# Later weight chunks and earlier row transposes at the start of a routed expert loop

**Trace summary.** One profiled execution on the slowest core, in us unless ns is written; L12 is line 12 of the kernel. 1 busy time (PEld: TensorE's weight loads), 2 busy tenths in 40 slices (PEclk: granted clock), 3 DMA queues, 4 the chain that ended last, 5 costly groups with the idle time before them and its releaser, 6 DMA issues.

```text
span 537.9 us, 10864 instructions
## 1 busy us (share of the span) xinstructions
PE 514.0 (96%) x3668; PEld 439.0 (82%) x3668; DVE 323.5 (60%) x924; ACT 174.0 (32%) x495; POOL 283.3 (53%) x301
## 2 busy tenths in 40 slices
PE   8888999999999998999999999999989999999986
PEld 7876887888777897989999999999967778776655
DVE  5864444444446798987576786789866634343342
ACT  4201222222324534344333443434344322222220
POOL 0035666665433766567565455556553477665320
PEclk9779999999999999999999999999999999999999
DMA  7979998688383223222224122322269285796347
GB/s 212 336 214 314 332 353 317 208 296 278 104 296 102 87 70 99 60 60 78 61 71 126 41 79 70 98 60 60 69 197 333 55 317 152 255 299 216 119 177 258
DMA packets 55516, 93.23 MB, mean 173 GB/s; under 512 B 7456, under 2 KB 38176, under 8 KB 55456
## 3 DMA queue, kind: packets, MB, share of 16 engines
q1 hardware_dynamic: 46240, 71.49, 41.1%
q0 software_dynamic: 6912, 18.88, 10.7%
q10 hardware_dynamic: 2304, 2.10, 1.1%
HBM read 79.86 MB, written 12.58 MB: 172 GB/s over the span
## 4 chain that ended last, share of the span: by engine, by line
PE 77%; DVE 8%; DMA 6%; issue 4%; POOL 3%; ACT 1%; SPq 1%; POOLq 0%; DVEq 0%
PE bank L1625 12%; PE bank L1620 9%; PE bank L1752 9%; PE bank L1806 7%; PE bank L1646 6%; PE bank L1644 6%; PE bank L1788 4%; PE bank L1763 4%; PE bank L1794 3%; PE bank L1572 3%; PE bank L1774 3%; DMA v_all<-z_dram 2%; PE bank L1452 2%; DMA decay_all<-xn_dram,ids 2%; PE bank L1634 2%
## 5 line engine op out<-in xcount | busy, mean ns | idle before, releaser
L597 POOL DMA_INDIRECT decay_all<-xn_dram,ids x72 | 69.8, 970 | 85.7 <-PE bank L1572 37.5
L608 POOL DMA_INDIRECT z_dram<-probs_all,dest x72 | 70.6, 980 | 46.8 <-ACT probs_all L840 32.3
L674 POOL TENSOR_TENSOR shared<-shared 128x512 f32<-128x512 f32 x39 | 50.2, 1287 | 43.0 <-DVE shared L1344 43.0
L1625 PE MATMUL bank<-w_ch_sb,oT_all 128*128 128x256 f32 x256 | 67.8, 387 | 0.0
L1752 PE MATMUL bank<-split_sb 128*128 128x512 f32 x240 | 64.4, 404 | 0.3 <-POOL split_sb L646 0.3
L832 ACT ACTIVATE rot<-bank 128x224 f32<-128x224 f32 x72 | 25.8, 358 | 113.5 <-PE bank L1625 113.5
L1620 PE MATMUL bank<-w_exp_sb,oT_all 128*128 128x192 f32 (+1 forms) x336 | 53.2, 330 | 2.9 <-ACT oT_all L802 1.8
L1806 PE MATMUL bank<-split_sb 128*128 128x256 f32 x384 | 53.7, 289 | 1.0 <-DVE split_sb L1366 1.0
L1625 PEld LDWEIGHTS bank<-w_ch_sb,oT_all 128*128 128x128 f32 x256 | 45.8, 190 | 8.9 <-issue 5.6
L1233 DVE TENSOR_TENSOR rot<-rot,bank 128x96 f32<-128x96 f32 x72 | 17.8, 247 | 55.2 <-ACT rot L832 55.1
L1806 PEld LDWEIGHTS bank<-split_sb 128*128 128x128 f32 x384 | 47.9, 190 | 1.7 <-POOL split_sb L575 1.5
(11 more groups left out here) (233 smaller groups left out, 1037.3 us busy)
## 6 DMA issues: line engine op xcount, KB each, us to landing
shared<-w_up_piece SPq DMA_DIRECT2D x32, 448.0 KB, 5.4
w_exp_sb<-w_exp SPq DMA_DIRECT2D x32, 384.0 KB, 5.9
shared<-w_down_piece SPq DMA_DIRECT2D x32, 256.0 KB
w_ch_sb<-w_ch SPq DMA_DIRECT2D x16, 384.0 KB, 6.1
shared<-z_dram SPq DMA_DIRECT2D x8, 512.0 KB, 5.6
wq_all<-wq SPq DMA_DIRECT2D x32, 128.0 KB, 2.1
decay_all<-decay SPq DMA_DIRECT2D x32, 128.0 KB, 2.2
wo_all<-wo SPq DMA_DIRECT2D x32, 128.0 KB, 2.1
```

Of the source, the lines that this page charges most:

```text
L597: pool.indirect_dma_start(out=xg[s], out_offset=None, in_=rows, in_offset=bass.IndirectOffsetOnAxis(ap=ids[late(t)][:, SEQ[l][t]:SEQ[l][t] ...
L608: pool.indirect_dma_start(out=z_dram[l][:, :], out_offset=bass.IndirectOffsetOnAxis(ap=dest[late(t)][:, SEQ[l][t]:SEQ[l][t] + 1], axis=0), ...
L674: nc.gpsimd.tensor_tensor(dst, rope_a[r % 2], rope_b[r % 2], ALU.add).then_inc(roped, 1)
L1625: ins = nc.tensor.matmul(h2[rows, :, MI:WI], xgT[s][:, k, rows], up_c[:, k * 2 * CI:(k + 1) * 2 * CI].rearrange("p (a n) -> p a n", a=2), ...
```

**Starting point.**

| what | value |
|---|---|
| time, median of 3 runs | 537.99 us (536.57 to 539.64) |
| the profiled execution: time, span | 539.82 us, 537.9 us |
| TensorE (PE) busy | 514.0 us, 96% of the span |
| its weight loads (PEld) | 439.0 us, 82% |
| VectorE (DVE), ScalarE (ACT), GpSimd (POOL) busy | 60%, 32%, 53% |
| chain of waits that ended last | PE 77%, DVE 8%, DMA 6%, issue 4%, POOL 3% |
| loop one's gathers 0 to 3 are issued at | 34.57, 35.99, 37.26, 38.51 us |
| loop one, 46 to 60 us | PE busy 14.00 of 14.00 us, DMA share 1.04 |

**Computes.**

```python
def _moe(x2d, Wg, Wu, Wd, cw):
    g = jnp.einsum('th,ehi->eti', x2d, Wg)
    u = jnp.einsum('th,ehi->eti', x2d, Wu)
    a = jax.nn.silu(g) * u * cw.T[:, :, None]
    return jnp.einsum('eti,eih->th', a, Wd)
...
large = _moe(x, Wg, Wu, Wd, cw_large)      # 32 experts, inner width 96, top 4 per token
small = _moe(x, cWg, cWu, cWd, cw_small)   # 16 chunk experts, inner width 128, one per two experts
return (large + SMALL_SCALE * small).reshape(B, S, H)
...
x = x + 0.5 * _L0_ffn_ref(_layernorm(x, axis=-1), ...)
x = x + _L0_attn_ref(_layernorm(x, axis=-1), ...)
x = x + 0.5 * _L0_ffn_ref(_layernorm(x, axis=-1), ...)
```

**Change tried.** Chunks 7 to 15 of loop one's weights all wait for the fourth gather (`XG` is 4); before, chunks 7 to 12 waited for the first gather, and 13 to 15 for the second to fourth. The row transposes of tiles 1 and 2 are issued between the expert's and the chunk expert's up matmuls of the tile ahead, instead of after them.

```diff
             for c in range(NCH):
                 if c >= NCH - BEHIND:
-                    sp.wait_ge(xg_ready[0][max(0, c - (NCH - XG))], 16)
+                    sp.wait_ge(xg_ready[0][XG - 1], 16)
                     sp.wait_ge(w_in[c - DEPTH], 48)
                 load_chunk(c)
...
-            def up(t):
+            def up(t, between=None):
                 s, n = slot_of(l, t)
                 pe.wait_ge(xgT_ready[s], n + 1)
                 pe.wait_ge(act_ready[s], n)
...
                         nc.tensor.matmul(h2[rows, :, 0:MI], xgT[s][:, k, rows],
                                          up_e[:, k * 2 * MI:(k + 1) * 2 * MI].rearrange("p (a n) -> p a n", a=2),
                                          start=(k == 0), stop=(k == KD - 1), skip_group_check=True)
+                if between:
+                    between()
                 for k in range(KD):
                     for rows, up_c, _ in chunk_groups(t):
                         ins = nc.tensor.matmul(h2[rows, :, MI:WI], xgT[s][:, k, rows],
...
                     if 2 <= t < MIN_TILES - 1:
                         rows_T(pe, 0, t + 1)
-                    up(t)
-                    if t < 2:
-                        rows_T(pe, 0, t + 1)
+                    up(t, (lambda: rows_T(pe, 0, t + 1)) if t < 2 else None)
```

**After the run.** Change in run time: +0.74%.

With the change the kernel takes 542.64 us (median of 7 runs, 541.43 to 544.91), beside 538.42 us before (7 runs, 536.57 to 539.85): a ratio of 1.0074 with a 95% interval of 1.0047 to 1.0101, so slower by 0.74%. The profiled execution with the change took 541.43 us, its span is 539.6 us.

The account below looks back on a forecast made before the run. The prediction took TensorE to set the time in loop one, with DMA engines full until about 85. Its terms, -2.9 + 4.0 = +1.1 us, plus a possible 1 to 3 us of clock, led to 539.2 us, range 535.5 to 542.0.

Parts of the forecast that it names:

- The gain at the start: Start of loop one: both early waits vanish, tile 2's up matmuls start at about 42.8 instead of 45.74, 2.9 us earlier.
- The wait at tile 16: First quad tile: up pieces land at about 86.4, TensorE arrives at 82.4 and waits 4 us.
- the forecast's own terms: Landing of the quad's up pieces: near 83.1, chunks starting 3.9 us later, about 0.5 us off for gathers passing first.
- The sum for loop one: Loop one: 2.9 us gained at the start against 4.0 us of waiting at tile 16, +1.1 us.
- The clock behind the wait: After the new gap at tile 16: if the clock drops to half speed as before, another 1 to 3 us go.
- the bad case as written: Whole kernel: the +1.1 us of loop one plus the upper 3 us for a half-speed clock after the new gap.
- The strongest way to the other side: Loop one's weight stream catches up, pieces land by 82.4, the whole 2.9 us stays: 535.1 us; no separate chance given.

Follow-up runs that it names:

- second trace: The whole change, unaltered, timed and traced once more: 543.52 us (10 runs), ratio 1.0086 to the kernel before; traced execution 542.07 us.
- The second pair: Repeat traces of the whole change and of the kernel before, both unaltered: traced executions 542.07 and 539.15 us, medians 543.52 and 539.22 us.

**Why the prediction was wrong: the wait came as forecast, the clock behind it was left out, and part of the loss has no place yet.**

The main cause of the loss is a wait that the change makes. Holding chunks 7 to 15 back until the fourth gather sends the whole stream of weights about 3 us later, and the pieces of the first quad tile, which stand at the end of that stream, no longer land before tile 16 needs them. With only the chunks' wait changed the kernel took 543.14 us, as much as with everything; with only the transposes moved it took 539.32, the same as before within 0.3%; with the whole change but the pieces issued 10 us earlier the wait was gone and the kernel took 537.14. The wait moves tile 16 by only 0.75 us, though, and the median rose by 4.2 us, from 538.42 to 542.64; the traces place only part of that.

- **The gain at the start** was forecast as 2.9 us: no wait for the copy of tile 1's rows, none for the fourth gather. That is what happened: tile 2's up matmuls began at 42.49 instead of 45.74, 4.0 us behind tile 0's instead of 7.0. In the trace of the kernel before, the fourth gather took 6.9 us between weight loads; held clear of them, the gathers issued up to 40 us took 2.7 to 3.3. (The Trainium skill, "DMA: Bandwidth & Descriptors", "Issuing engines are not separate DMA queues", says that DMAs from sync and GpSimd run on the same 16 engines and interleave; the two gather times agree.)
- **The wait at tile 16** was forecast as 4 us, from pieces that land at 86.4 (the forecast's own terms add up to 86.5) and a TensorE that arrives at 82.4. It was 3.92 us, with a start at 86.08; in a second trace 4.60 us and 85.75. The sum for loop one, +1.1 us, came out at +0.75 in the first trace. The DMA share of the kernel before, 1.03 from 38 to 82 us, made this possible to see in advance: with the engines full, a start 3.3 us later was caught up by only 0.6 us at the pieces.
- **The clock behind the wait** is the step that failed, as far as the traces show. The forecast took the sum for loop one as the change of the whole time. The clock was priced at 1 to 3 us, but as an "if", and the forecast of 539.2 us left most of it out; the range ended at 542.0, although the bad case as written, 538 + 1.1 + 3, reaches 542.1. The second trace shows a cost: the clock went to half speed, 1.2 GHz, right behind the 4.60 us in which TensorE stood idle, and came back near 90. From the start of tile 16 to the first matmul behind the loop that trace took 147.44 - 85.75 = 61.69 us; without the fall, in the first trace and in the kernel before, it was 60.07. The fall cost 1.6 us there, and nothing in the first trace. Even in every run it would bring the forecast's +1.1 us to only +2.7, against 4.2 measured, so this term doesn't explain the miss alone. (The Trainium skill, "TensorE: Matmul & The Clock Gate", "HAM oscillation — how this bites in real kernels", describes the same: a wait for a DMA throttles the clock, and the matmuls behind it start cold. The second trace agrees; the first, with 3.92 us, shows no fall.)
- **How often** the clock fell behind the wait isn't shown. A run's mean clock doesn't say where it fell: the trace with the fall behind the wait and the one without it both have 0.984, and the second has its fall late in the program, 0.57 from 524 to 528 us, where it cost next to nothing (the part behind the second loop took 23.2 us, 23.1 before). Low clocks do go with long times. Of 21 runs with an idle wait (the change, twice timed, and its chunk wait alone) ten had a mean clock of 0.981 or less, and took 544.7 us on average; the other eleven, the traced fall among them, took 541.8. In 39 comparison runs of the kernel before no clock was below 0.984. But with the transposes alone, and no wait at tile 16, three of ten runs had 0.981, and the one of them that was traced shows its fall at 522 to 526 us and 1.00 around tile 16. With the wait filled by unread matmuls no clock was below 0.983 and no run above 543 us, but the median was still 542.05, with a fill about 0.5 us too long, so the clock behind the wait seems the smaller part of the loss.
- **What stays open:** the medians moved by 4.2 us, and the traces locate 0.75 us at tile 16 and, in one of two, 1.6 us of clock. The rest, about 2 to 3.5 us, is not located, and the traces can't locate it: the traced execution with the change was the fastest of its seven (541.43 us), that of the kernel before near its slowest (539.82), so they differ by only 1.6 us, of which 0.75 lies at tile 16 and 0.65 between loop one and the attention. The second pair (542.07 and 539.15) differs by 2.9 us: 0.72 at tile 16 (85.75 against 85.03), 1.6 of clock, 0.4 behind loop one and about 0.2 later. Two stretches vary from trace to trace, with the wait and without it: the way from loop one to the attention, 13.6 to 14.7 us, and the part behind the second loop, 23.0 to 25.35. Whether they are longer in the untraced runs isn't shown. Nor is it shown that the rest hangs on the wait. The time fell by 5.5 us when the wait of about 4 us was taken away (537.14 us), which speaks for it; but that kernel too gained only 1.65 of the 3 us expected, which speaks against it.

The strongest way to the other side, that the weight stream catches up and 2.9 us stay, did not happen: the pieces were issued 2.7 us later, and the last of them took 10.2 us to land, 9.8 before.

**What to carry to other kernels.**

When a change delays a transfer in a stretch where the DMA engines are full, everything queued behind it comes later by nearly the same time (here 2.7 of 3.3 us); look for the first consumer at the end of that stream, and compare its slack (here 2.2 us, 83.1 against 85.33) with the delay. A gain upstream of a point where a DMA sets the time becomes a wait there. Reordering the stream so that the pieces for that point go earlier paid here: 537.14 us instead of 542.64. Price a new idle gap of TensorE by its length and by the clock behind it, and put the second into the forecast with its odds, not beside it. A mean clock doesn't say where in the program the clock fell; only a trace of that run does.

**What the runs showed of the hardware that was not expected.**

The clock after a gap is not the same from run to run: behind 3.92 us of idling it stayed at 1.00, behind 4.60 us of the same wait in the same kernel it was at 0.57 in the next 2 us. Nor does the length of the gap alone tell: with the first quad tile's pieces issued earlier, TensorE waited 1.16 us and, after two transposes, 0.57 us at the start of loop one, and the clock was at 0.50 from 40 to 42 us. The times of the change spread more widely, 540.3 to 547.7 us in one set of ten, against 536.5 to 540.9 us for the kernel before in 19 runs beside them; the one traced fall cost 1.6 us, so whether the clock makes this spread isn't shown.
